# Decode of four early tiles moved behind the coefficients of another tile, with one product of the last tile moved between its row comparisons

## The chip, the cores and the metric

One core of a Trainium2 chip runs one launch of the kernel. The metric is the device time of that launch in microseconds; the time before is the median of three runs. TensorE is also called PE, VectorE DVE, ScalarE ACT, GpSimd POOL, and SP issues all DMAs.

## The reference

4096 tokens of width 256, in 64 sequences of 64, go through one layer:

```
x = x + tanh(g0) * cross_attention(layernorm(x), ctx)     # 16 heads of 16, causal, keys and values from ctx
x = x + tanh(g1) * retrieval_ffn(layernorm(x))

h    = W_down @ silu(W_up @ x + b_up) + b_down            # 256 -> 1024 -> 128
q    = (W_q @ h) in 2 x 8 heads of 64
sim  = q . keys                                           # 2 x 8 heads, 45 keys each
top 8 of each side, all 64 pair sums, top 8 of those      # 8 experts of 2048 per head, 64 slots per token
z    = silu((h . down_embed[expert]) * softmax(scores))
out  = sum over slots of z * up_embed[expert]
```

## The kernel before, in words

The tokens are cut into 32 tiles of 128. A tile goes through five stages, one per turn, and in a turn five tiles are in work at once: in turn i these are L = tile i (load, first norm), A = i-1 (attention, second norm), Fw = i-2 (dense part, similarities, top 8), B = i-3 (which experts and gates), Ct = i-4 (gather, coefficients, product with the up embeddings). So in turn 4, the first with all five, B is tile 1 and Ct tile 0. Turns 2 and 3 have an order of their own (`early`).

Each engine has one queue of instructions whose order is written out by hand in its `turn` function; between engines stand only semaphores. What an engine waits for holds everything behind it in its queue.

**How the retrieval is done.** Expert e is split in a row e mod 128 and a column e // 128. For each tile, TensorE first computes z, the product of h with all 2048 down embeddings. The wanted entries are picked from it by matmuls with one-hot matrices. fp32 is kept by splitting z in three bf16 parts: the top half of z, of zl = z - top (POOL L403) and zll = zl - top (POOL L376, in `rest`).

VectorE's steps, for a tile while it is Fw, then B, then Ct:

- as Fw: `best_keys` (L753: 16 maxima MAX8 L756, pair sums L759), `best_sums` (L778: 8 maxima L781), `searches` (L798: 16 pairs of match load and index search, L788, whose result is `topi`, released as top_i).
- as B: `best_numbers` (L792: 8 pairs, L795), `decode_keys` (L809: shift, mask, a cast L817, differences `dif` L820, comparison L823), `decode_picked` (L826: up to the row numbers r_h, L846), `gates_of_slots` (L763: softmax, and a cast of the column numbers L770), `hot_T` (L718: the two row comparisons L722, 128x4096 each, on rows that a DMA has spread over 128 partitions).
- as Ct: `columns` (L938, L943: the column comparison, released as hotc), `gathered` (L700: the picks L709), `gathered_sum` (L716), the tanh form of SiLU on the 64 values (L969 to L992), `coef_parts` (L724: six instructions L730, the three bf16 parts of the coefficients), `residual` (L803).
- for A: `scores_max` (L735, L737), `attended` (L857, writes oT at L860), `statistics2`, `norm2`; for L: `statistics`, `norm`.

From turn 5 on, the order of VectorE before is: columns, best_numbers and decode of B, gathered and scores_max, coef_parts, attended, best_keys, gates_of_slots, statistics, hot_T, statistics2, norm, half of best_sums, norm2, the rest of best_sums, searches, residual. In turn 4 alone best_numbers, decode and gates_of_slots of tile 1 stand between coef_parts and attended, and hot_T behind the searches.

TensorE in a full turn: up (L1128, with L1226 and L1229 between), values, gather 0 (L1094), scores (bias L1144, products L1149), gather 1 to 3, hidden (L1250), probs_T, dense (L1161), attend, similarity, dense, scatter 0 to 3 (L1115), output (L1213, which needs oT), slots_T (L1175: transposes of the gates), the last product (L1393), normed_T and inputs_T within it, and then the next turn. gather 0 needs hot_T's first half, zll and the residual of the tile before; gather 2 and 3 need the picks of gather 0 and 1. scores needs both groups of SiLU on ScalarE:

```
if Fw and Ct:
    Fw.wait(f"act{g}")
```

ScalarE in a full turn: copies of the turned inputs (L449), then

```
if B and 1 < B.t < TILES - 1:
    repeat_top(B)
if Fw and Ct:
    up_silu(0)
```

`repeat_top` (L588) waits for top_i of B, that is for the searches of the turn before, and writes `top_rep`. Behind it come SiLU (L456) of both halves with `masked_keys` (L512) between, the exponentials of attention (L487), `expert_exp` (L593, waits for dif), copies of z, of the similarities and of the coefficients (`coef_copy`, L496).

POOL in a turn: `rest` of B (once r_h is there), the power for L's norm (L386), the power for A's norm (L391), then zl of Fw (L403), which waits for the two norms. For tile 1 POOL also makes `top_rep` (L372).

SP in a turn (L309 to L340): the loads of x and ctx for L; once r_h of B is there, two stores of the row numbers, two loads that spread them over 128 partitions, and behind `hot_T` two DMA transposes, which scatter needs in the next turn; then the store of Ct's output.

## Time and profile before

| what | us |
|---|---|
| median of 3 runs | 1160.2 (1156.79 to 1160.84) |
| the profiled execution, its own time | 1154.66 |
| its span, first to last instruction | 1152.9 |
| busy: TensorE matmul, weight load | 1110.2, 997.2 |
| busy: VectorE, ScalarE, POOL | 992.9, 756.0, 331.0 |
| mean granted TensorE clock | 0.990 |

Times in rows count from the start of the span. A row of the timeline gives start, duration, engine, line, operation, written and read tiles with their shape, how many instructions it merges, and in brackets the engine's idle time before it with what ended it. A matmul's busy time is modelled, so the distance from one start to the next says more than the duration of one.

### The profile page before, as it was taken

Reading aid. Unit: us, or ns where it says so; the run is one execution under the profiler, and the core shown is the slowest. Engines: PE = TensorE matmul, PEld = TensorE weight load, DVE = VectorE, ACT = ScalarE, POOL = GpSimd, SP = SyncE. Lnnn points to the kernel's source line nnn. Section 1 sums busy time; section 2 is a strip of 40 time slices with the busy share of each in tenths; the row PEclk is TensorE's granted clock in tenths of the full one; section 3 lists DMA queues with packets and bytes.
Section 4 is the critical chain, followed back from the end, with each engine's and each line's share of the span. In section 5 each row is a group of like instructions: output and inputs, shape, how many; then the busy total and the mean of one; then the engine's idle time right before and its main releaser. Section 6 shows DMA issues by size and latency. Waiting matters only on the chain.

```text
span 1152.9 us, 48103 instructions
## 1 busy us (share of the span) xinstructions
PE 1110.2 (96%) x19196; PEld 997.2 (86%) x19196; DVE 992.9 (86%) x4244; ACT 756.0 (66%) x2582; POOL 331.0 (29%) x151
## 2 busy tenths in 40 slices
PE   6887999999999999999999999999999999999878
PEld 4777989898988899998989898989989888999867
DVE  3589988889888988988889988899898889998884
ACT  4774776666876666777666677666677766667411
POOL 4132133323223323223322322332322332321220
PEclk9998999999999999999999999999999999999989
DMA  9153665664466564456466456556545657544682
GB/s 210 36 134 97 160 160 101 147 154 119 124 160 127 121 160 126 126 145 160 96 152 149 123 125 160 130 118 159 132 124 141 160 89 158 147 123 119 154 191 46
DMA packets 304949, 154.54 MB, mean 134 GB/s; under 512 B 282735, under 2 KB 295895, under 8 KB 296535
## 3 DMA queue, kind: packets, MB, share of 16 engines
q1 hardware_dynamic: 304727, 151.47, 54.8%
q8 instruction: 153, 2.51, 0.9%
q14 instruction: 69, 0.57, 0.1%
HBM read 79.62 MB, written 4.72 MB: 73 GB/s over the span
## 4 chain that ended last, share of the span: by engine, by line
PE 89%; DVE 4%; DMA 2%; issue 2%; SPq 1%; ACT 1%; POOL 0%; DVEq 0%
PE bank L1393 19%; PE bank L1115 13%; PE bank L1094 13%; PE bank L1128 9%; PE bank L1161 9%; PE bank L1250 5%; PE bank L1169 3%; PE bank L1229 3%; PE bank L1213 3%; PE bank L1149 2%; PE bank L1187 2%; PE bank L1240 2%; PE bank L1264 2%; PE bank L1226 1%; PE bank L1268 1%
## 5 line engine op out<-in xcount | busy, mean ns | idle before, releaser
L1393 PE MATMUL bank<-ue,coef 128*128 128x256 f32 x1024 | 233.2, 382 | 1.4 <-ACT coef L449 1.4
L1393 PEld LDWEIGHTS bank<-ue,coef 128*128 128x128 f32 x1024 | 191.2, 192 | 25.4 <-ACT coef L449 1.6
L376 POOL TENSOR_TENSOR zll<-zl 128x2048 bf16<-128x2048 f32 x32 | 115.3, 3602 | 246.1 <-DVE r_h L846 246.0
L386 POOL TENSOR_TENSOR rstd<-veps,minus_half 128x1 f32<-128x1 f32 x32 | 66.1, 2067 | 411.8 <-DVE veps L868 411.8
L1094 PEld LDWEIGHTS bank<-z,hot_rT 128*128 128x128 bf16 x1984 | 150.2, 96 | 23.3 <-issue 22.3
L1115 PEld LDWEIGHTS bank<-uc,hot_r 128*128 128x128 bf16 x5952 | 152.7, 96 | 13.8 <-issue 10.1
L1115 PE MATMUL bank<-uc,hot_r 128*128 128x32 bf16 x5952 | 155.8, 177 | 8.6 <-issue 7.8
L487 ACT ACTIVATE P<-bank,smax 128x64 f32<-128x64 f32 x512 | 152.3, 350 | 8.5 <-DVE smax L737 4.7
L1094 PE MATMUL bank<-z,hot_rT 128*128 128x32 bf16 x1984 | 156.5, 177 | 0.8 <-DVE picked L709 0.8
L1094 PE MATMUL bank<-zll,hot_rT 128*128 128x32 bf16 x1984 | 155.6, 176 | 0.3 <-issue 0.3
L1094 PE MATMUL bank<-zl,hot_rT 128*128 128x32 bf16 x1984 | 155.6, 176 | 0.0
L1094 PEld LDWEIGHTS bank<-zll,hot_rT 128*128 128x128 bf16 x1984 | 150.4, 96 | 0.4 <-issue 0.4
L1094 PEld LDWEIGHTS bank<-zl,hot_rT 128*128 128x128 bf16 x1984 | 150.7, 96 | 0.0
L449 ACT ACTIVATE coef<-bank 128x512 f32<-128x512 f32 x128 | 76.4, 597 | 96.2 <-PE bank L1115 96.2
L730 DVE TENSOR_TENSOR uc<-hot_c,u_h 64x1024 bf16<-64x1024 bf16 x192 | 131.5, 685 | 3.3
L1161 PEld LDWEIGHTS bank<-hT,deT 128*128 128x128 f32 x1024 | 122.0, 192 | 7.1 <-issue 0.2
L403 POOL TENSOR_TENSOR zl<-z 128x2048 f32<-128x2048 f32 x32 | 115.3, 3602 | 44.4 <-DVE xn L892 20.7
L709 DVE TENSOR_TENSOR picked<-bank,hot_c 64x256 f32<-64x256 f32 x256 | 108.1, 422 | 19.9 <-PE bank L1094 8.6
L1161 PE MATMUL bank<-hT,deT 128*128 128x128 f32 x1024 | 125.1, 275 | 0.0
L1128 PE MATMUL bank<-xn2T,WupT 128*128 128x128 f32 x1024 | 124.8, 275 | 0.0
L487 ACT ACTIVATION_READ_ACCUMULATOR P<-bank,smax 128x1 f32 x512 | 124.6, 243 | 0.0
L1128 PEld LDWEIGHTS bank<-xn2T,WupT 128*128 128x128 f32 x1024 | 121.6, 192 | 2.3 <-issue 0.8
(162 smaller groups left out, 2164.8 us busy)
## 6 DMA issues: line engine op xcount, KB each, us to landing
hot_rT<-expert_rows SPq DMA_DIRECT2D x62, 1024.0 KB, 6.2
xt<-in_x SPq DMA_DIRECT2D x32, 128.0 KB, 2.5
out<-x1k SPq DMA_DIRECT2D x32, 128.0 KB, 2.1
ct<-in_ctx SPq DMA_DIRECT2D x32, 64.0 KB, 2.2
ue<-in_L_ffn_up_embed SPq DMA_DIRECT2D x1, 2048.0 KB, 13.7
z<-in_L_ffn_W_up SPq DMA_DIRECT2D x1, 1024.0 KB, 8.2
expert_rows<-r_h SPq DMA_DIRECT2D x64, 8.0 KB, 1.8
WupT<-expert_rows SPq DMA_DIRECT2D x1, 1024.0 KB, 4.7
```

Of the source, the lines that this page charges most:

```text
L376: nc.gpsimd.tensor_tensor(zll[:, zs, :, :], zl[:, zs, :, :], top_half(zl[:, zs, :, :]), ALU.subtract).then_inc(S["zll_ok"], 1)
L386: nc.gpsimd.tensor_tensor(rstd[:, :], veps[:, :], minus_half[:, :], ALU.pow).then_inc(S["rstd_ok"], 1)
L403: nc.gpsimd.tensor_tensor(zl[:, 1 - side, :, :], z[:, 1 - side, :, :], top_half(z[:, 1 - side, :, :]), ALU.subtract).then_inc(S["zl_ok"], 1)
L449: nc.scalar.activation(dst, src, ACT.Copy, scale=scale).then_inc(S[done], 1)
L487: last = nc.scalar.activation(P[:, h, :], bS[half][:, SEQ * n:SEQ * n + SEQ], ACT.Exp, bias=smax[:, h:h + 1], accum_out=rsum[:, h:h + 1])
L709: last = nc.vector.tensor_tensor(picked[rows, k % 2, :, :], (late_gather_banks if Ct.late else gather_banks)[k][rows, :].rearrange("s (q h ...
L730: last = nc.vector.tensor_tensor(uc[rows, n, :, C * half:C * half + C].rearrange("s q (c b) -> s q c b", b=2), hot_c[rows, :, :].rearrange ...
L1094: last = mm(bank[:, 32 * (q - 16 * k):32 * (q - 16 * k) + 32], (last_rT_parts if T.last else hot_rT_parts)[k // 2][:, q % (Q // 2), :], pa ...
L1115: last = mm(bank[:, 32 * (q - 16 * k):32 * (q - 16 * k) + 32], (last_r_parts if Ct.last else hot_r_parts)[k // 2][:, q % (Q // 2), :], uc[ ...
L1128: last = mm(bank[:, 128 * m:128 * m + 128], WupT[:, k, 128 * c:128 * c + 128], xn2T[:, k, :], start=(k == 0), stop=(k == 1))
L1161: last = mm(bS[n % 2][:, 128 * m:128 * m + 128], deT[:, R * c:R * c + R], hT[:, :], start=True, stop=True)
L1393: last = mm(bG0[:, 0:DM], coef[:, c, :, :].rearrange("r h q -> r (h q)"), ue[:, c, :], start=(c == 0), stop=(c == C - 1))
```

## The change

VectorE, turns 4 to 7 (B = tile 1 to 4; `late` in the diff): the decode of B goes behind coef_parts and attended. For tiles 1 and 2 that is all of best_numbers, decode_keys and decode_picked; for tile 3 best_numbers stays at the head of the turn, for tile 4 best_numbers and decode_keys. gates_of_slots follows the decode, best_keys and all of best_sums come behind norm2, and hot_T to the end of the turn, behind residual. attended now stands ahead of the decode in turn 4 as well.

POOL, in these turns: `rest` of B goes from the head of the turn to behind the two powers and waits for the row sums of Fw (best_v) too; zl of Fw then waits for hotc of B, which is the column comparison of the next turn.

ScalarE: expert_exp of tiles 1 to 3 goes between the second and third coef_copy. TensorE: slots_T goes into the last product, behind 8 of its 16 terms. In the turn in which the last tile is B, coef_parts(0) goes between the two row comparisons.

```diff
--- before.py
+++ after.py
@@ -231,6 +231,12 @@
                     self.eng.wait_ge(S[name], 16 * self.pair)
 
         DEPTH = 5
+
+        NUMBERS_AHEAD, KEYS_AHEAD, PICKED_AHEAD = 3, 4, 5
+
+        def decoded_behind(A, B, Ct):
+
+            return bool(A and B and Ct) and B.t < PICKED_AHEAD
 
         def one_turn(eng, turn, i):
 
@@ -378,7 +384,8 @@
             def turn(L, A, Fw, B, Ct, side):
                 if B and B.t == 1:
                     repeat_top(B)
-                if B and B.t > 0:
+                late = decoded_behind(A, B, Ct)
+                if B and B.t > 0 and not late:
                     B.wait("rh_ok")
                     rest(B, side)
                 if L:
@@ -398,6 +405,11 @@
                         A.wait("xn2_ok")
                     if L:
                         L.wait("xn_ok")
+                    if late:
+                        Fw.wait("best_v")
+                        B.wait("rh_ok")
+                        rest(B, side)
+                        B.wait("hotc")
                     if B and B.t == 0:
                         B.wait("hotrT1")
                     nc.gpsimd.tensor_tensor(zl[:, 1 - side, :, :], z[:, 1 - side, :, :], top_half(z[:, 1 - side, :, :]), ALU.subtract).then_inc(S["zl_ok"], 1)
@@ -632,7 +644,7 @@
                     exps(1)
                 if Fw:
                     hidden()
-                if A and B and Ct and Ct.t > 0:
+                if A and B and Ct and B.t >= KEYS_AHEAD:
                     expert_exp(B)
                 if Fw and Fw.last:
                     similarities(0)
@@ -661,13 +673,14 @@
                     z_copy(3)
                     if B:
                         keep_x1()
-                if Ct and Ct.t == 0:
-                    expert_exp(B)
                 if B and not A:
                     slots_sm()
                 if Ct:
                     coef_copy(0)
                     coef_copy(1)
+                if A and B and Ct and B.t < KEYS_AHEAD:
+                    expert_exp(B)
+                if Ct:
                     coef_copy(2)
                 if Ct:
                     coef_copy(3)
@@ -947,9 +960,14 @@
 
                 if Ct and not (B and B.last):
                     columns(Ct, cs)
-                if B and late_numbers(B) and Ct.t > 0:
-                    best_numbers(B)
-                    decode(B)
+                late = decoded_behind(A, B, Ct)
+                if B and late_numbers(B):
+                    if B.t >= NUMBERS_AHEAD:
+                        best_numbers(B)
+                    if B.t >= KEYS_AHEAD:
+                        decode_keys(B)
+                    if B.t >= PICKED_AHEAD:
+                        decode_picked(B)
                 if Ct:
                     gathered(0)
                 if A and (Ct or not Fw):
@@ -992,51 +1010,57 @@
                     nc.vector.tensor_tensor(u_h[:, 2, :, :], u_l[:, :].unsqueeze(2).to_broadcast([128, Q, 2]), u_h[:, 1, :, :], ALU.subtract).then_inc(S["uh3"], 1)
                     if B and B.last:
                         hot_T(0)
+                    coef_parts(0)
+                    if B and B.last:
                         hot_T(1)
-                    coef_parts(0)
                     coef_parts(1)
                     coef_parts(2)
-                if Ct and Ct.t == 0:
-                    best_numbers(B)
-                    decode(B)
+                if A:
+                    attended()
+                if late:
+                    if B.t < NUMBERS_AHEAD:
+                        best_numbers(B)
+                    if B.t < KEYS_AHEAD:
+                        decode_keys(B)
+                    decode_picked(B)
                     gates_of_slots()
-                if A:
-                    attended()
                 if A and not Fw:
                     copy_weights(dve, WDN[1])
                 if Fw and Fw.last:
                     hot_T(0)
                     hot_T(1)
                     columns(B, side)
-                if Fw and Ct:
+                if Fw and Ct and not late:
                     best_keys()
-                if A and B and Ct.t > 0:
+                if A and B and not late:
                     gates_of_slots()
                 if L:
                     statistics()
-                if A and B and Ct.t > 0:
+                if A and B and not late:
                     hot_T(0)
                     hot_T(1)
                 if A:
                     statistics2()
                 if L:
                     norm()
-                if A and Fw:
+                if A and Fw and not late:
                     best_sums(range(RH // 2))
                 if A:
                     norm2()
+                if late:
+                    best_keys()
                 if Fw:
-                    best_sums(range(RH // 2 if A else 0, RH))
+                    best_sums(range(RH // 2 if A and not late else 0, RH))
                     searches()
-                if Ct and Ct.t == 0:
-                    hot_T(0)
-                    hot_T(1)
                 if Fw and Fw.last:
                     decode(Fw)
                 if Ct and Ct.last:
                     residual(Tile(dve, Ct.t - 1), side)
                 if Ct and not (B and B.last) and not (Fw and Fw.last):
                     residual(Ct, cs)
+                if late:
+                    hot_T(0)
+                    hot_T(1)
 
 
             start(dve, turn, 0)
@@ -1373,7 +1397,7 @@
                 if A and not Fw:
                     for n in DE:
                         transpose_weights(n)
-                if A and B:
+                if A and B and not decoded_behind(A, B, Ct):
                     slots_T()
                 if Fw and Fw.last:
                     for k in range(4):
@@ -1385,6 +1409,8 @@
                     if Ct.t == 0:
                         pe.wait_ge(S["ue_in"], 16)
                     for c in range(C):
+                        if c == C // 2 and decoded_behind(A, B, Ct):
+                            slots_T()
                         if c == 3 * C // 4:
                             if A:
                                 normed_T()
```

## Rows read from the trace of the kernel before

**Rows 1.** TensorE's waits, 60 to 1060 us: line, waited for, us, times, longest.

```profile
PE bank L1213 <- DVE oT L860: 4.3, 1, 4.3
```

**Rows 2.** Timeline of TensorE, seven places: start us, us, engine, line, operation, tiles, count.

```profile
97.65 2.55 PE L1115 MATMUL bank<-uc,hot_r 128*128 128x32 bf16 x96
...
119.08 0.61 PE L1128 MATMUL bank<-xn2T,WupT 128*128 128x128 f32 x4
...
153.48 0.72 PE L1128 MATMUL bank<-xn2T,WupT 128*128 128x128 f32 x5
...
160.51 0.41 PE L1144 MATMUL bank<-causal,ident_h 64*64 64x512 bf16 x4
...
173.95 4.95 PE L1115 MATMUL bank<-uc,hot_r 128*128 128x32 bf16 x192
...
187.38 0.50 PE L1128 MATMUL bank<-xn2T,WupT 128*128 128x128 f32 x3
...
255.86 0.83 PE L1128 MATMUL bank<-xn2T,WupT 128*128 128x128 f32 x6
```

**Rows 3.** Timeline of VectorE, turn 4.

```profile
97.28 0.09 DVE L795 MATCH_VALUE_LOAD besti<-best,sums 128x8 f32 x1
...
102.88 0.21 DVE L765 TENSOR_REDUCE exs<-ex 128x8 f32<-128x64 f32 x1
...
103.24 3.48 DVE L770 CAST sm_in<-rc_i 128x128 f32<-128x128 uint32 x1
```

**Rows 4.** Timeline of POOL, turn 4.

```profile
103.04 3.60 POOL L376 TENSOR_TENSOR zll<-zl 128x2048 bf16<-128x2048 f32 x1 [18.11 <-DVE r_h L846]
```

**Rows 5.** Windows: stretch, us, busy of PE, PEld, DVE, ACT, POOL, PEclk, DMA, GB/s.

```profile
106.65:113.48 6.83, 5.98 (x15) 4.80 (x16) 6.59 (x38) 0.76 (x4) 1.33 (x3) 0.50 0.82 307
```

**Rows 6.** Timeline of VectorE, turn 6 (a steady one).

```profile
153.69 0.48 DVE L806 SCALAR_TENSOR_TENSOR x1k<-bank,gates,x1k 128x256 f32<-128x256 f32 x1 [1.78 <-PE bank L1393]
...
154.68 0.09 DVE L795 MATCH_VALUE_LOAD besti<-best,sums 128x8 f32 x1
...
156.37 0.19 DVE L812 TENSOR_SCALAR ab_i<-besti 128x64 uint32<-128x64 uint32 x1
...
156.70 0.23 DVE L817 CAST ab_h<-ab_i 128x128 bf16<-128x128 uint32 x1
...
157.70 0.69 DVE L830 TENSOR_TENSOR eq<-eq,top_rep 128x1024 bf16<-128x1024 bf16 x1
...
160.62 0.86 DVE L709 TENSOR_TENSOR picked<-bank,hot_c 64x256 f32<-64x256 f32 x2 [0.29 <-PE bank L1094]
...
161.86 1.29 DVE L737 TENSOR_REDUCE smax<-bank 128x8 f32<-128x512 f32 x2 [0.39 <-PE bank L1149]
...
173.77 0.42 DVE L860 TENSOR_TENSOR oT<-bank,rT 128x256 f32<-128x256 f32 x1
...
182.05 0.60 DVE L781 MAX8 best<-sums 128x8 f32<-128x64 f32 x4
...
186.10 0.20 DVE L788 FIND_INDEX8 topi<-top,sims 128x8 uint32<-128x45 f32 x1
```

**Rows 7.** Timeline of VectorE, the last turn but one.

```profile
1118.34 1.28 DVE L722 TENSOR_SCALAR deT<-deT,p_iota 128x4096 bf16<-128x4096 bf16 x1 [1.41 <-DMA deT<-expert_rows]
...
1119.54 4.21 DVE L730 TENSOR_TENSOR uc<-hot_c,u_h 64x1024 bf16<-64x1024 bf16 x6
```

**Rows 8.** Timeline of ScalarE, turn 6.

```profile
152.50 1.06 ACT L449 ACTIVATE top_rep<-topi 128x1024 bf16<-128x1024 uint32 x1
...
155.47 1.14 ACT L456 ACTIVATE up_act<-bank,bup_sb 128x128 f32<-128x128 f32 x4 [0.61 <-PE bank L1128]
...
156.94 0.38 ACT L449 ACTIVATE qT<-bank 128x256 f32<-128x256 f32 x1 [0.32 <-PE bank L1229]
```

**Rows 9.** Timeline of TensorE, the last turn but one.

```profile
1123.96 0.40 PE L1115 MATMUL bank<-uc,hot_r 128*128 128x32 bf16 x9 [1.66 <-issue]
```

**Rows 10.** The page's DMA issues: tiles, queue, operation, count, KB each, us to landing.

```profile
hot_rT<-expert_rows SPq DMA_DIRECT2D x62, 1024.0 KB, 6.2
```

More of the change, by code:

```diff
@@ L994, in turn @@
                         hot_T(0)
+                    coef_parts(0)
+                    if B and B.last:
                         hot_T(1)
-                    coef_parts(0)
                     coef_parts(1)
                     coef_parts(2)
-                if Ct and Ct.t == 0:
-                    best_numbers(B)
-                    decode(B)
-                    gates_of_slots()
                 if A:
                     attended()
+                if late:
[4 more added lines that the diff above has]
+                    decode_picked(B)
+                    gates_of_slots()
                 if A and not Fw:
```

## The prediction, made before the changed kernel was run

> **What bounds the kernel now.** TensorE is the busiest engine by the table of busy times, VectorE the next. So read TensorE's waits first, between 60 and 1060 us: one stands out, 4.3 us for oT, the scaled attention output (line 860) [rows 1]. Then its timeline, for the pace. I call the first matmul of L1128 the start of a turn. A steady turn takes 187.38 - 153.48 = 33.90 us; from the start of its scatter (L1115) to the next turn it is 187.38 - 173.95 = 13.43 [rows 2]. In turn 4, the first full one, the same stretch is 119.08 - 97.65 = 21.43 [rows 2]: 8.0 us too long. VectorE's rows say why: behind the coefficients it searches and decodes tile 1 from 97.28, and one small cast there takes 3.48 us [rows 3], because POOL's second subtraction runs from 103.04 to 106.64 [rows 4]. Only then comes oT. After that gap the clock is granted at 0.50 for 6.83 us [rows 5], which is part of the 8.0.
>
> **Turn 4: the gain.** oT moves ahead of the decode and needs only the coefficients (97.28) and a ScalarE copy, which the steady turn has ready at that point. POOL's subtraction now waits for the later row sums, so the cast is free of it, and the exponential no longer stands ahead of the first coefficient copies. The transposes of the gates go into the middle of the last product, some 9 us behind the scatter's start at the steady spacing, near 107; the gates are ready by 97.3 + 0.4 (oT) + 5.6 (numbers and decode, 97.28 to 102.88 [rows 3]) + 0.8 = 104.1. So TensorE runs the steady 13.43 and turn 5 starts at 97.65 + 13.43 = 111.1 instead of 119.08: **-8.0 us**.
>
> **Turns 5 to 7: what the moved decode makes late.** In a steady turn VectorE goes from oT (173.77) to the end of the row searches (186.10 + 0.20 = 186.30) in 12.5 us [rows 6]. A late turn adds numbers and decode, 5.6. It takes out the two row comparisons, now last: 2.4 (1.28 each, less the 0.1 by which such rows overlap [rows 7]). It adds 0.5 for four maxima (0.60 with the overlap) that today fill the wait for POOL's power at 182.05 [rows 6]. That makes 16.2. In turn 4 the searches end at 97.3 + 16.2 = 113.5, which is 2.4 after the new start of turn 5. Today they end 1.1 before a turn starts.
>
> Who waits for that? ScalarE: its copy of the row numbers, top_rep, stands ahead of both groups of SiLU, and the score bias (L1144) on TensorE needs the second group. From the copy (152.50) to the bias (160.51) are 8.0 us, of which 0.61 and 0.32 are waits for TensorE [rows 2, 8]: 7.1 without them. So the bias can start 2.4 + 7.1 = 9.5 into the turn; it is due at 160.51 - 153.48 = 7.0. TensorE stands for 2.4 us (the bias of the first half need not wait, hence the lower digit) where it never waits today. Turn 5 takes 33.9 + 2.4 against 153.48 - 119.08 = 34.4 today: **+1.9**.
>
> For turn 6: the coefficients end 20.3 into a turn (173.77 - 153.48), plus 16.2, less 33.9: the searches end 2.6 late, **+2.6**. With tile 3's numbers at the head (156.37 - 154.68 = 1.7 [rows 6]) they are 0.9 late in turn 7; with tile 4's keys there too (157.70 - 156.37 = 1.3) they are on time in turn 8.
>
> **Turns 7 and 8: POOL against the decode at the head.** POOL's first subtraction now waits for the column comparison of the next turn, and everything behind it on POOL with it. It lasts 3.6 us, as its second does [rows 4], and lies beside VectorE's work at the head. The picks run beside POOL's second pass today (both follow r_h) and take 0.86 [rows 6]; I take the number searches to be unhurt likewise. The cast of [rows 3] was held until such a pass ended. In turns 5 and 6 only unhurt work follows. In turn 7 the searches end at 0.9; the residual (0.4) follows, the row comparisons wait to 1.7 for POOL's other pass, which starts with the searches, and end at 4.1; the column comparison takes 0.6 (with the residual 154.68 - 153.69 [rows 6]), so POOL runs from 4.8 to 8.4. The decode's cast (156.70) waits for that; the keys end 1.0 later (157.70), the first pick 0.86 after: 10.3. The score maxima follow, which in a steady turn start at 161.86 - 153.48 = 8.4: 2.0 late, rounded up, the 0.9 included. In turn 8 POOL runs from 3.7 to 7.3, the rest of the decode is 3.6, the pick 0.86: 11.8, 3.4 late. Turns 7 and 8 take 67.8 + 2.0 + 3.4 = 73.2 against 255.86 - 187.38 = 68.5 today [rows 2]: **+4.7**. The held cast is the nearest row for all of the decode; the bounds for each hold are 0 and 3.6.
>
> **The clock.** The 4.3 us gap of turn 4 brought 6.83 us at half rate, at most 3.4 lost [rows 5]. The new gaps are 2.4, 2.6, two of about 1, and 2.5 with 0.9. In turns 5 and 6 a slower stretch only shortens the next wait for ScalarE. For turn 8, behind which TensorE is the bound again, I take **+1.0**, between 0 and 3.4, nearer 0 since the gap is shorter and split. The Trainium skill ("TensorE: Matmul & The Clock Gate", section What's actually happening) says that half rate is the default state and that activity lifts it. By that rule each new gap would be answered by a slow stretch, and the sum would be that of the second rival. The row at 106.65 agrees with the rule.
>
> **The tail.** In the last turn but one the second row comparison (L722, 1118.34) first waits 1.41 us for its DMA, and the three coefficient products come after it, 4.21 in all [rows 7]. One of the three, 4.21 / 3 = 1.4, now fills that wait and doesn't delay the comparison. TensorE waited 1.66 for the coefficients there [rows 9], so the whole comes off the end: **-1.4**. If the DMA lands earlier nothing is gained; that is the other bound.
>
> **Queues.** SP issues two stores of row numbers, two loads and two transposes per tile, now later for tiles 2 to 4; the output store and the next input loads stand behind them. Row numbers are ready at 20.3 + 0.4 + 5.6 = 26.3 into a turn, the comparison comes at about 37; a load lands 6.2 after its issue [rows 10]. The transposes move the same megabyte; at 6.2 each, one behind the other, from 5 into the next turn they end at 17.4, and the scatter wants them at 20.5. So both cost 0; were a transpose 40% slower the scatter would wait 2. POOL's powers for the norms are freed of the subtraction ahead of them: 0.
>
> **Sum.** -8.0 + 1.9 + 2.6 + 4.7 + 1.0 - 1.4 = +0.8 us. The profiled execution took 1154.66 (span 1152.9), so 1155.5 on that scale; the median shown is 1160.2, 0.5% above it, so **1161.0**. The wait of turn 4 is spread over turns 5 to 8 rather than removed.
>
> **Rivals.**
> (a) *Clearly faster.* The searches reach ScalarE in time, and POOL's pass doesn't hold the decode at the head. Then turn 5 takes 33.9, turns 6 and 7 nothing extra; turn 8 keeps 3.6 + 5.6 + 0.86 - 8.4 = 1.7: -8.0 - 0.5 + (67.8 + 1.7 - 68.5) - 1.4 = -8.9, 1151.3. For it: the table of waits names no wait for ScalarE's SiLU today. Against: the copy stands ahead of it by program order, and VectorE's order is written out. If only the first holds the sum is -4.2, if only the second -3.0: both within 0.5%. Chance of a gain over 0.5%: 0.22.
> (b) *Slower.* The clock. If the gaps of turns 7 and 8 are each answered as that of turn 4 was, 2 x 3.4 stand in place of 1.0: +0.8 + 5.8 = +6.6, 1166.8. It decides from the point where a gap of some 2 us is enough to lower the clock and fp32 products follow. For it: the row at 0.50, and the skill's rule. Against: these gaps are shorter than 4.3 and split, and bf16 gathers follow them. Chance 0.18.
> (c) *Transposes late.* Up to 2 us in some turn, partly inside waits already counted: +2, 1163. It belongs to the middle case.
> That the change doesn't do what it says is excluded: tiles 1 to 4 are exactly those below the bound that have all three neighbours.
>
> **Numbers.** The middle case, with one or the other part wrong, 0.60. 0.5% is 5.8 us, about what a measurement can tell from no change. So faster 0.22, same 0.60, slower 0.18. The range runs from just short of rival (a) to rival (b): 1152 to 1167, which leaves out a tenth at each end.
>
> **What the changed profile would show.** Right: no wait for oT (L860) in turn 4, no 0.50 clock near 107, turn 5 starting near 111; waits at L1144 for up_act of 2 to 3 us in turns 5 and 6; top_rep on ScalarE starting after the turn's first matmul; a cast at L817 of 2 to 3 us in turns 7 and 8, with a wait at L1094 for picked; turn 9 starting some 1 to 2 us later than 255.86, the gain spent; the last 40 us shorter by 1.4. Wrong: L1144 never waiting, or casts at 0.23 as now (then rival a); half rate in or after turn 7 over long L1250 and L1161 rows (rival b).

## The result, and the profile after

The changed kernel takes 1162.82 us (median of 20 runs, 1157.54 to 1167.08) beside 1158.37 for the kernel before on the same chip (20 runs, 1153.8 to 1163.07). The ratio is 1.0038, 95% interval 1.0021 to 1.0056: slower by 0.4%, inside the 0.5% called no change above (the interval ends just past it), and 4.4 us where 0.8 was forecast.

The profiled execution of the changed kernel was the slowest of its 20 (1167.08, span 1165.3), that of the kernel before (1154.66) near the fast end of its runs. So the profiles are 12.4 us apart, and have to be compared stage by stage. The windows of the kernel before, cut at the first matmul of turns 3, 5, 9 and 33 (columns as in [rows 5]; the mean granted clock is the third figure from the end, and 0.50 is half rate, 1.2 of 2.4 GHz):

```profile
53.88:119.08 65.20, 55.70 (x765) 48.21 (x764) 59.04 (x276) 40.20 (x148) 22.06 (x11) 0.92 0.39 102
119.08:255.86 136.78, 135.96 (x2390) 122.73 (x2388) 122.11 (x529) 94.99 (x325) 40.91 (x16) 1.00 0.63 146
255.86:1073.43 817.57, 814.63 (x14326) 735.59 (x14325) 730.87 (x3164) 569.52 (x1944) 242.92 (x95) 1.00 0.56 136
1073.43:1152.90 79.47, 63.30 (x1337) 58.29 (x1335) 58.01 (x208) 19.86 (x45) 10.80 (x3) 0.91 0.56 126
```

The same four stretches of the changed kernel:

```profile
55.04:113.67 58.63, 52.49 (x765) 46.23 (x764) 50.61 (x246) 39.44 (x147) 14.86 (x9) 0.94 0.40 106
113.67:264.14 150.47, 139.75 (x2390) 125.19 (x2389) 133.13 (x559) 95.76 (x325) 42.72 (x18) 0.97 0.60 135
264.14:1084.46 820.32, 815.22 (x14326) 735.76 (x14325) 731.24 (x3164) 569.49 (x1944) 242.96 (x95) 1.00 0.56 135
1084.46:1165.33 80.87, 65.24 (x1337) 59.60 (x1335) 57.94 (x208) 19.75 (x45) 10.80 (x3) 0.89 0.57 124
```

Turns 3 and 4 are 6.6 us shorter, turns 5 to 8 are 13.7 longer. The third stretch, which no edit touches, differs by 2.7; over the ten other kernels without extra work there it lay between 816.4 and 819.9, so most of this is scatter. The third figure behind the length is one to keep in mind: VectorE's busy time. It falls by 8.4 in turns 3 and 4 (59.04 to 50.61) and rises by 11.0 in turns 5 to 8 (122.11 to 133.13).

The table of TensorE's waits of the changed kernel, 100 to 300 us, against [rows 1] ("issue" means that the profile shows nothing that the engine waited for):

```profile
PE bank L1118 <- DVE picked L722: 4.6, 4, 2.9
PE bank L1168 <- issue: 3.8, 4, 1.6
PE bank L1168 <- ACT up_act L468: 2.3, 4, 0.6
```

The wait for oT is gone. In its place stand the gather (L1118, L1094 before), which waits for the picks, and the score bias (L1168, L1144 before), which waits for SiLU. They add up to 10.7 us, where the kernel before has 0.8 in turns 5 to 8: 9.9 of the 13.7 are such waits. The windows of turns 5 to 8, against the turn starts in [rows 2]:

```profile
113.67:150.23 36.56, 34.53 (x599) 30.96 (x598) 31.03 (x131) 23.76 (x81) 8.43 (x4) 0.95 0.54 123
150.23:186.76 36.53, 34.33 (x599) 30.77 (x598) 32.34 (x148) 23.76 (x81) 9.42 (x5) 1.00 0.65 136
186.76:223.61 36.85, 34.85 (x598) 30.98 (x597) 33.02 (x134) 23.70 (x81) 8.43 (x5) 1.00 0.57 131
223.61:264.14 40.53, 36.02 (x599) 32.47 (x598) 36.73 (x151) 24.55 (x82) 16.44 (x6) 0.92 0.66 148
```

Turn 5, ScalarE's timeline, against [rows 8]:

```profile
116.25 1.06 ACT L461 ACTIVATE top_rep<-topi 128x1024 bf16<-128x1024 uint32 x1 [3.45 <-DVE topi L801]
121.90 1.24 ACT L468 ACTIVATE up_act<-bank,bup_sb 128x128 f32<-128x128 f32 x4
```

And TensorE's, against the bias in [rows 2]:

```profile
122.20 0.40 PE L1168 MATMUL bank<-causal,ident_h 64*64 64x512 bf16 x2 [1.44 <-issue]
123.19 0.40 PE L1168 MATMUL bank<-causal,ident_h 64*64 64x512 bf16 x2 [0.58 <-ACT up_act L468]
```

The copy starts 2.58 into the turn, held 3.45 by the searches, and the bias pays 2.0. In turns 7 and 8 the bias still pays 0.9 each. Turn 8 is the dearest. VectorE's timeline there:

```profile
225.00 0.46 DVE L819 SCALAR_TENSOR_TENSOR x1k<-bank,gates,x1k 128x256 f32<-128x256 f32 x1
225.38 3.12 DVE L735 TENSOR_SCALAR hot_rT<-hot_rT,p_iota 128x4096 bf16<-128x4096 bf16 x2
228.42 0.68 DVE L956 TENSOR_TENSOR hot_c<-c_sm,col_iota 128x1024 bf16<-128x1024 bf16 x1
...
230.70 2.13 DVE L825 TENSOR_SCALAR ab_i<-besti 128x64 uint32<-128x64 uint32 x1
...
236.50 0.86 DVE L722 TENSOR_TENSOR picked<-bank,hot_c 64x256 f32<-64x256 f32 x2
```

POOL's timeline of the same stretch:

```profile
222.62 3.60 POOL L382 TENSOR_TENSOR zll<-zl 128x2048 bf16<-128x2048 f32 x1 [4.38 <-DVE best L794]
229.18 3.60 POOL L415 TENSOR_TENSOR zl<-z 128x2048 f32<-128x2048 f32 x1 [2.96 <-DVE hot_c L956]
```

And TensorE's, at the gather that waits longest:

```profile
237.51 0.18 PE L1118 MATMUL bank<-z,hot_rT 128*128 128x32 bf16 x1 [2.90 <-DVE picked L722]
```

VectorE is still searching when the turn begins (223.61): the residual starts at 225.00, 1.4 into it. Then come the row comparisons of tile 4, the column comparison, and numbers and decode of tile 5. The shift, 0.19 in [rows 6], ends with POOL's pass at 232.8. The first picks end 13.75 into the turn (237.36), and TensorE stands for 2.90. Half rate sets in during this wait, in the window 236.84 to 243.67:

```profile
236.84:243.67 6.83, 5.49 (x109) 5.41 (x110) 6.30 (x16) 4.85 (x32) 3.43 (x1) 0.50 0.56 133
```

The last turn but one, VectorE's timeline, against [rows 7]:

```profile
1127.81 1.38 DVE L743 TENSOR_TENSOR uc<-hot_c,u_h 64x1024 bf16<-64x1024 bf16 x2
1129.40 1.29 DVE L735 TENSOR_SCALAR deT<-deT,p_iota 128x4096 bf16<-128x4096 bf16 x1 [0.21 <-DMA deT<-expert_rows]
```

And TensorE's scatter, against [rows 9]:

```profile
1133.61 2.65 PE L1139 MATMUL bank<-uc,hot_r 128*128 128x32 bf16 x100 [0.25 <-issue]
1137.52 2.60 PE L1139 MATMUL bank<-uc,hot_r 128*128 128x32 bf16 x92 [1.26 <-issue]
```

The first product does fill the DMA's wait (1.41 became 0.21) and the gap ahead of the scatter falls from 1.66 to 0.25. But the scatter, whose 192 matmuls ran through in 5.15 before, now stops half way, for 1.26.

### The profile page after: what moved, and what is told of

Read it like the earlier page. It is cut to its first block, busy times and chain, and to the rows that moved or that the text cites. A ratio compares the mean times of both kernels' runs of the same rounds, so it can differ in the third digit from the quotient of the medians.

```text
span 1165.3 us, 48107 instructions
## 1 busy us (share of the span) xinstructions
PE 1114.9 (96%) x19196; PEld 1000.8 (86%) x19196; DVE 995.8 (85%) x4244; ACT 755.9 (65%) x2582; POOL 325.7 (28%) x151
## 4 chain that ended last, share of the span: by engine, by line
PE 79%; DVE 6%; issue 2%; ACT 1%; SPq 1%; DMA 1%; POOL 0%; DVEq 0%; ACTq 0%
PE bank L1419 16%; PE bank L1139 13%; PE bank L1118 12%; PE bank L1185 8%; PE bank L1152 8%; PE bank L1274 5%; PE bank L1193 3%; PE bank L1253 2%; PE bank L1237 2%; PE bank L1211 2%; PE bank L1173 2%; PE bank L1288 1%; PE bank L1264 1%; SPq L344 1%; PE bank L1292 1%
## 5 line engine op out<-in xcount | busy, mean ns | idle before, releaser
L393 POOL TENSOR_TENSOR rstd<-veps,minus_half 128x1 f32<-128x1 f32 x32 | 60.8, 1899 | 444.6 <-DVE veps L881 444.6
L1118 PEld LDWEIGHTS bank<-z,hot_rT 128*128 128x128 bf16 x1984 | 150.8, 96 | 30.2 <-issue 27.7
L1139 PEld LDWEIGHTS bank<-uc,hot_r 128*128 128x128 bf16 x5952 | 152.8, 96 | 15.2 <-issue 11.4
L1139 PE MATMUL bank<-uc,hot_r 128*128 128x32 bf16 x5952 | 156.2, 177 | 9.9 <-issue 9.7
L1118 PE MATMUL bank<-z,hot_rT 128*128 128x32 bf16 x1984 | 157.4, 177 | 7.2 <-DVE picked L722 7.2
L1118 PE MATMUL bank<-zll,hot_rT 128*128 128x32 bf16 x1984 | 156.5, 177 | 0.6 <-issue 0.6
L1118 PE MATMUL bank<-zl,hot_rT 128*128 128x32 bf16 x1984 | 156.5, 177 | 0.0
L1118 PEld LDWEIGHTS bank<-zll,hot_rT 128*128 128x128 bf16 x1984 | 151.0, 96 | 0.7 <-issue 0.7
L1118 PEld LDWEIGHTS bank<-zl,hot_rT 128*128 128x128 bf16 x1984 | 151.4, 96 | 0.0
## 6 DMA issues: line engine op xcount, KB each, us to landing
ue<-in_L_ffn_up_embed SPq DMA_DIRECT2D x1, 2048.0 KB, 12.4
```

The lines of the kernel that those rows point to most:

```text
L393: nc.gpsimd.tensor_tensor(rstd[:, :], veps[:, :], minus_half[:, :], ALU.pow).then_inc(S["rstd_ok"], 1)
L1118: last = mm(bank[:, 32 * (q - 16 * k):32 * (q - 16 * k) + 32], (last_rT_parts if T.last else hot_rT_parts)[k // 2][:, q % (Q // 2), :], pa ...
L1139: last = mm(bank[:, 32 * (q - 16 * k):32 * (q - 16 * k) + 32], (last_r_parts if Ct.last else hot_r_parts)[k // 2][:, q % (Q // 2), :], uc[ ...
```

## The experiments

All times of one row come from one profiled execution, medians and ratios from repeated runs (10 to 12 of each; 20 of changed, 8 of no_rows4 and only 2 of max_more) beside the kernel before (whose own median was 1157.2 to 1158.4 each time). "3-4" is the length of turns 3 and 4, "5-8" of turns 5 to 8, "VectorE" its busy time over both. Within turns 5 to 8, "half" is the time at a granted clock of 0.50 and "waits" the sum of TensorE's waits in the table of waits.

| kernel | median | ratio to before, 95% interval | 3-4 | 5-8 | VectorE | half | waits |
|---|---|---|---|---|---|---|---|
| before | | | 65.20 | 136.78 | 181.2 | 0 | 0.8 |
| changed | 1162.82 | 1.0038 (1.0021 to 1.0056) | 58.63 | 150.47 | 183.7 | 10.2 | 10.7 |
| tail_only | 1154.79 | 0.9982 (0.9963 to 1.0002) | 65.52 | 136.58 | 180.9 | 0 | 0.5 |
| early_only | 1166.88 | 1.0070 (1.0042 to 1.0098) | 57.66 | 154.20 | 183.8 | 23.9 | 9.4 |
| rep_later | 1158.14 | 1.0006 (0.9982 to 1.0031) | 58.60 | 149.62 | 183.9 | 13.7 | 8.5 |
| zl_later | 1158.76 | 1.0021 (1.0000 to 1.0041) | 58.67 | 149.57 | 180.5 | 17.1 | 8.0 |
| both_later | 1155.61 | 0.9982 (0.9959 to 1.0004) | 58.22 | 146.03 | 180.6 | 10.2 | 5.6 |
| pool_only | 1154.28 | 0.9979 (0.9954 to 1.0005) | 61.95 | 138.51 | 179.1 | 0 | 2.3 |
| one_late | 1153.99 | 0.9977 (0.9957 to 0.9998) | 58.41 | 143.41 | 178.6 | 10.2 | 3.9 |
| max_more | 1170.83 | 1.0103 (1.0059 to 1.0147) | 65.08 | 137.35 | 181.0 | 0 | 1.2 |
| no_rows4 | 1161.25 | 1.0028 (0.9990 to 1.0065) | 58.08 | 147.68 | 181.4 | 3.4 | 8.9 |
| pool_tail | 1154.43 | 0.9960 (0.9937 to 0.9983) | 61.24 | 139.68 | 179.0 | 3.4 | 2.2 |

Two readings of this table help with all that follows. Kernels with the same early tiles differ in 5-8 by up to 0.8 (before, tail_only, max_more) and 1.2 (pool_only, pool_tail), so smaller differences say nothing. And what a kernel's 5-8 has above the 136.8 of the kernel before is its additional waits plus a rest that goes with the time at half rate: the rest is 0.3 or less where there is none, 1.5 and 2.8 at 3.4, 3.5 to 4.5 at 10.2, and 5.1, 5.6 and 8.8 at 13.7, 17.1 and 23.9. By this the 13.7 of the changed kernel are 9.9 of waits and 3.8, most of it for the clock. How much half rate an execution has differs from one to the next, so for what an edit does to the chains the waits are the better column.

### The two parts of the change, each alone

tail_only is the kernel before with

```diff
                     if B and B.last:
                         hot_T(0)
+                    coef_parts(0)
+                    if B and B.last:
                         hot_T(1)
-                    coef_parts(0)
                     coef_parts(1)
```

> The kernel before with only the last tile's first coefficient product between its two row comparisons. Theory: the product fills a wait for a DMA, and the end comes 1.4 us earlier than before (1157 beside 1158.4). Rival: the scatter starts 1.4 earlier but then meets a second wait further on, as in the changed kernel, where a gap of 1.26 us stands inside the scatter, and the end stays where it was, or comes up to 2 us later when a slower clock follows.

early_only is the changed kernel with this edit undone.

> The changed kernel with the last tile's products as before. If the moved product gains 1.4 us, this is 5.8 above the kernel before (4.4 measured for the whole change, plus 1.4); if it gives nothing or costs something, 3 to 4.4 above.

The gap ahead of the last scatter, and the gap within it, in TensorE's timeline of tail_only (L1116 is the scatter):

```profile
1122.18 2.65 PE L1116 MATMUL bank<-uc,hot_r 128*128 128x32 bf16 x100 [0.16 <-issue]
1125.27 2.46 PE L1116 MATMUL bank<-uc,hot_r 128*128 128x32 bf16 x92 [0.44 <-issue]
```

1.66 became 0.16, and 0.44 came back half way. So the row gains 1.50 - 0.44 = 1.1; in the changed kernel it was 1.41 - 1.26 = 0.15. The medians point the same way and are larger: tail_only stands 2.4 below the kernel before, with an interval that just reaches no change, and the ratio of early_only, 1.0070, is 8.1 us above the kernel before where 5.8 were expected, and 0.0032 above that of the changed kernel (3.7 us), with intervals that meet. The last stretch as a whole does not show it: it takes 79.72 in tail_only and 79.47 in the kernel before, 77.8 to 81.0 in all kernels with the moved product and 79.4 to 82.9 in those without. So the tail part gains about 1 by its rows, 2 to 4 by the repeated runs, whose intervals are as wide, and the early tiles are the whole loss. What the second half of the scatter waits for has not been tried: the profile names only "issue", and early_only, without the moved product, has such a gap too (2.24).

### ScalarE's copy moved out of the way

rep_later is the changed kernel with

```diff
-                if B and 1 < B.t < TILES - 1:
+                if B and 1 < B.t < TILES - 1 and not decoded_behind(A, B, Ct):
                     repeat_top(B)
...
                     values(1)
+                if B and B.t > 1 and decoded_behind(A, B, Ct):
+                    repeat_top(B)
```

> The changed kernel with ScalarE's copy top_rep of tiles 2 to 4 moved from ahead of both SiLU groups to behind the values. Theory: late searches delay SiLU, and by it the score bias, through this copy. Then turns 5 and 6 fall from 36.6 and 36.5 us to 33.9, turn 7 by up to 0.9, and the whole is 5.3 to 6.2 below the changed kernel: 1 to 2 below the kernel before. Rival: the extra time of turns 5 and 6 is the clock, or VectorE that is late for the picks and maxima as well; then the waits move to the picks or the products lengthen, and the whole stays within 2 us of the changed kernel.

The windows of turns 5 to 7:

```profile
113.27:147.88 34.61, 33.98 (x599) 30.53 (x598) 31.29 (x133) 23.78 (x82) 8.43 (x4) 1.00 0.55 128
147.88:183.31 35.43, 34.37 (x599) 30.74 (x598) 32.28 (x146) 23.81 (x82) 9.42 (x5) 1.00 0.61 146
183.31:221.82 38.51, 36.16 (x598) 32.77 (x597) 33.02 (x134) 23.14 (x81) 8.42 (x5) 0.91 0.51 120
```

Turns 5 and 6 fell to 34.61 and 35.43, nearly as expected, and nothing is left of the waits at the bias in turns 5 to 7, 5.1 us. So the chain from the late searches by the copy to SiLU and the bias is shown. But 3.0 us came back in these turns as other waits, 1.7 of it for the picks, most in turn 7, which rose from 36.85 to 38.51, and all waits together fell only from 10.7 to 8.5. The four turns are 0.85 shorter, with 3.4 more at half rate. By the ratios the whole fell by 3.7 us (0.0032), between the 5.3 to 6.2 of the theory and the 2 of its rival, and further than these stages explain; the profile after, the slowest of its runs, is part of that.

### POOL's first subtraction moved out of the way

zl_later is the changed kernel with

```diff
-                        B.wait("hotc")
+                        if Fw.t < KEYS_AHEAD:
+                            B.wait("hotc")
+                        elif Fw.t < PICKED_AHEAD:
+                            Fw.wait("eq_ok")
+                        else:
+                            Fw.wait("rh_ok")
```

> The changed kernel with POOL's first subtraction of tile 4 started by the end of its key decode, and of tile 5 by its row numbers, instead of by the column comparison of the tile ahead. Theory: the shift (2.13 us in turns 7 and 8) falls to 0.2, the picks come 2 us earlier, TensorE's wait for them (0.77 in turn 7, 2.90 and 0.68 in turn 8) falls by about that, and the half rate behind the wait of turn 8 goes too: turn 7 from 36.9 to about 36, turn 8 from 40.5 to 35 to 37, so 4 to 6 below the changed kernel, level with the kernel before. Rival: the picks are late because the searches and the decode are late, POOL or not; then the shift is short but the waits stay and 1 us is gained at most.

VectorE's timeline in turn 8:

```profile
229.32 0.20 DVE L830 TENSOR_SCALAR ab_i<-besti 128x64 uint32<-128x64 uint32 x1
```

TensorE's waits for the picks in the same turn:

```profile
234.20 0.18 PE L1123 MATMUL bank<-z,hot_rT 128*128 128x32 bf16 x1 [0.97 <-DVE picked L727]
236.32 0.21 PE L1123 MATMUL bank<-z,hot_rT 128*128 128x32 bf16 x1 [0.77 <-DVE picked L727]
```

And the window of the slow clock:

```profile
235.49:242.32 6.83, 6.06 (x73) 6.00 (x71) 5.24 (x13) 4.86 (x33) 5.07 (x2) 0.50 0.57 134
```

The hold is gone (2.13 to 0.20) and the wait fell from 2.90 to 0.97. Turn 7 is 35.92, as expected. Yet turn 8 is 39.54, only 1.0 shorter, and 5.6 longer than a steady turn: the same 6.83 us of half rate came behind the small waits too. And turn 6, whose waits stayed as they were, took 37.67 instead of 36.53; this execution has half rate there as well:

```profile
157.33 0.63 PE L1173 MATMUL bank<-causal,ident_h 64*64 64x512 bf16 x2 [1.59 <-issue]
```

```profile
156.99:163.81 6.82, 6.12 (x140) 4.50 (x141) 3.53 (x8) 5.60 (x27) 2.07 (x1) 0.50 0.99 203
```

All waits of turns 5 to 8 fell by 2.7. By the ratios the whole fell by 2.0 us (0.0017), where 4 to 6 were expected.

### Both together

both_later is the changed kernel with the edits of rep_later and zl_later.

> The changed kernel with both edits: top_rep behind the values, and POOL's first subtraction of tiles 4 and 5 behind their decode. Theory of the prediction (two separate waits, each a cost of its own): turns 5 and 6 near 34, turn 7 near 35, turn 8 near 37, the whole 6 to 8 below the changed kernel and 3 below the kernel before. Second theory (VectorE's queue is the second bound; in turn 8 it is busy for 36.7 us where a steady turn needs 30.5, so what turn 4 puts off is paid there whatever waits): the turns 5 to 8 together still take some 9 to 11 us more than in the kernel before, less the 2 us by which the shift was held in two turns, and the whole is within 3 us of the kernel before.

The windows of turns 7 and 8:

```profile
181.34:218.89 37.55, 35.52 (x598) 32.04 (x597) 31.09 (x134) 22.91 (x81) 8.42 (x5) 0.95 0.50 123
218.89:258.22 39.33, 36.70 (x599) 33.14 (x597) 35.40 (x151) 24.71 (x82) 16.43 (x6) 0.91 0.69 155
```

The four turns took 34.57, 34.58, 37.55 and 39.33: 9.3 above the kernel before, and 4.4 below the changed kernel, with the same 10.2 at half rate. TensorE's waits fell by 5.1, about the sum of the 2.2 and 2.7 of the single edits, and by the ratios the whole stands 6.5 below the changed kernel (0.9982 beside 1.0038), about the sum of 3.7 and 2.0. So the two waits are separate costs and the gains add up, as the first theory has it; the whole falls in its 6 to 8 too. The stages don't: turns 7 and 8 are some 2.4 longer each than it expected, and the 9.3 that are left fit the second theory. But that theory's cause is not shown here. In turn 7 VectorE is busy for 31.09, only 0.6 more than in a steady turn, and the turn takes 37.55; TensorE waits for 2.0 there, and 3.4 of the turn are at half rate.

### VectorE's slack ahead of its searches

max_more is the kernel before with 16 more maxima for tiles 8 to 27 (`spare` is a tile of its own):

```diff
                 def searches():
+                    if 8 <= Fw.t < 28:
+                        Fw.wait("best_v")
+                        for n in range(2 * RH):
+                            nc.vector.max(spare[:, n, :], sums[:, n % RH, :, :].rearrange("p a b -> p (a b)"))
```

> The kernel before with 16 more row maxima on VectorE (2.2 us by the rows of eight in 1.1) ahead of the row searches in each of 20 steady turns; their results are used by nothing. It measures VectorE's slack. If VectorE can take in 3.4 us per turn (33.9 less 30.5 busy), nothing changes. If its queue has only the one idle gap of 0.38 and the 1.1 us by which its searches end ahead of a turn, each turn takes 0.7 to 1.8 us more, 14 to 36 in all.

The stretch from turn 9 to turn 33:

```profile
255.01:1089.85 834.84, 822.64 (x14327) 739.64 (x14326) 770.25 (x3484) 569.68 (x1944) 242.97 (x95) 1.00 0.55 133
```

VectorE's busy time rose by 39.4 (770.25 - 730.87), 1.97 a turn, and the stretch by 17.3 (834.84 - 817.57), 0.86 a turn; the median of the whole, 1170.83, is 13 higher. So VectorE takes in 1.1 us a turn here (1.97 - 0.86), not the 3.4 by which it is idle (33.9 less 30.5).

Two rows of this stretch say who pays, one of ScalarE's and one of TensorE's waits; neither stands in the same table of the kernel before:

```profile
ACT top_rep L450 <- DVE topi L789: 36.7, 20, 2.0
```

```profile
PE bank L1149 <- ACT up_act L457: 8.6, 16, 0.6
```

It is the chain of turns 5 and 6 again: in each of the 20 turns the copy waits for the searches, and behind it SiLU and the bias are late. The searches, which ended 1.1 to 1.6 ahead of a turn, now end 0.5 to 1.1 into it. So the 1.1 is by how much the searches can slip before the bias waits for the copy. It is not VectorE's room in general: VectorE itself still waits for the scores by up to 1.0 a turn, and what it could take in with the copy out of the way was not tried.

### Tile 1 alone late

one_late is the changed kernel with

```diff
-        NUMBERS_AHEAD, KEYS_AHEAD, PICKED_AHEAD = 3, 4, 5
+        NUMBERS_AHEAD, KEYS_AHEAD, PICKED_AHEAD = 2, 2, 2
...
-                        B.wait("hotc")
+                        Fw.wait("rh_ok")
```

> The changed kernel with tile 1 alone decoded behind the coefficients (and POOL's first subtraction of tile 2 behind that tile's row numbers); from turn 5 on everything stands as in the kernel before. If VectorE's queue is what is paid, turn 5 pays at once: VectorE is busy for some 36 us there, turn 5 takes 38 to 40 and turns 6 to 8 about 34 each, so turns 5 to 8 take 141 to 143 (136.8 before, 150.5 in the changed kernel), and with the 6.6 to 7.5 us gained in turns 3 and 4 the whole is 1 to 4 below the kernel before: the ladder over four tiles is then not only useless but costs some 8. If spreading helps, as the steps over tiles 1 to 4 suppose, this is worse than the changed kernel: turn 5 over 45.

```profile
112.29:152.64 40.35, 37.05 (x598) 33.22 (x597) 36.50 (x163) 24.70 (x82) 17.42 (x6) 0.87 0.69 158
152.64:187.22 34.58, 34.15 (x599) 30.78 (x598) 30.57 (x132) 23.73 (x82) 10.22 (x4) 1.00 0.56 129
```

This window of turn 5 looks like that of turn 8 above: VectorE busy for 36.5, the turn 40.35. From turn 6 on VectorE needs its 30.6 again and the turns are steady. Turns 5 to 8 take 143.4, a little over the 141 to 143 expected and 7.1 less than in the changed kernel, at the same 10.2 of half rate; the waits are 6.8 less. Part of this is the freed shift (0.20 in turn 5), since the edit takes POOL's subtraction out of its way too; both_later, which is spread over four tiles without the hold and with the copy moved, takes 2.6 more than this. By this difference most of the 7.1 is the hold and the copy, met in several turns; no run parts the two from the spreading itself. But turns 3 to 8 together are only as long as in the kernel before (201.8 beside 202.0), and the ratio of 0.9977 is about that of tail_only (0.9982), whose product this kernel also moves: putting off tile 1 gains nothing that shows.

### The row comparisons taken out of turn 8

no_rows4 leaves out most of tile 4's row comparisons. It is the changed kernel with

```diff
+                    if B.t == 4:
+                        rT = rT[:, 0:1, 0:1]
                     nc.vector.tensor_scalar(rT, rT, p_iota[:, 0:1], None, ALU.is_equal).then_inc(S[f"hotrT{part}"], 1)
```

> The changed kernel in which tile 4's two row comparisons (the ones that VectorE does at the head of turn 8) compare one element per partition instead of 4096, so that tile 4's gather works on wrong rows: that part of the computation is left out. It takes 2.5 us of work, and the 0.6 by which the first was held, out of VectorE's queue in turn 8 and changes nothing else. If turn 8 is as long as VectorE's queue (36.7 us busy of 40.5), it falls by 2.5 to 3.1, to about 37.5, and the picks start that much earlier. If it is as long as it is because of POOL's subtraction, which still starts by the column comparison, or because of the clock, the shift is held as long or longer and turn 8 stays within 1 us of 40.5.

The window of turn 8:

```profile
220.63:258.20 37.57, 34.91 (x598) 31.21 (x597) 34.41 (x151) 24.51 (x82) 16.43 (x6) 1.00 0.76 162
```

The shift in VectorE's timeline:

```profile
225.39 2.13 DVE L827 TENSOR_SCALAR ab_i<-besti 128x64 uint32<-128x64 uint32 x1
```

And the first wait for the picks in TensorE's timeline:

```profile
232.19 0.18 PE L1120 MATMUL bank<-z,hot_rT 128*128 128x32 bf16 x1 [0.57 <-DVE picked L722]
```

Turn 8 is 37.57 as expected, although the shift was held for 2.13 as before. The waits for the picks fell from 2.90 and 0.68 to 0.57 and 0.76, 2.25 less, and the clock stayed at 1.00 all the turn; the rest of the 3.0 came with the full rate. VectorE is busy for 34.41 instead of 36.73. So the work that VectorE has ahead of the picks is part of what makes turn 8 long, beside the hold, which stayed. That the half rate went with the wait is so in this one execution; by the ratio (1.0028 beside 1.0038, intervals that overlap) the whole does not tell.

### Only the held cast of turn 4

pool_only is the kernel before with

```diff
                 if B and B.t > 0:
-                    B.wait("rh_ok")
+                    B.wait("p_ok" if B.t == 1 else "rh_ok")
                     rest(B, side)
```

> The kernel before with one edit: in turn 4 POOL's second subtraction of tile 1 waits for the finished gates instead of the row numbers, so that the cast of the column numbers (3.48 us, held until the subtraction ended) comes ahead of it; nothing is put off on VectorE. If VectorE's queue is what is paid for, this takes 3.3 us out of it for good: turn 4 falls from 43.6 to about 40.3 us, turn 5 and later stay as before, the whole is 3 us below the kernel before, and up to 3.4 more if the wait that is left (about 1 us for oT) brings no half rate. If the held cast was only the visible end of something else, turn 4 stays within 1 us.

VectorE's timeline of turn 4:

```profile
104.27 0.18 DVE L770 CAST sm_in<-rc_i 128x128 f32<-128x128 uint32 x1
...
106.95 2.02 DVE L759 TENSOR_TENSOR sums<-top 128x512 f32<-128x512 f32 x1
```

POOL's and TensorE's rows beside it, one fence each:

```profile
104.83 3.60 POOL L376 TENSOR_TENSOR zll<-zl 128x2048 bf16<-128x2048 f32 x1 [19.71 <-DVE sm_in L774]
```

```profile
105.26 1.93 PE L1213 MATMUL bank<-WoT,oT 128*128 128x256 f32 x4 [1.06 <-DVE oT L860]
```

The cast takes 0.18 instead of the 3.48 of [rows 3], and TensorE waits for oT 1.06 instead of 4.3. Turns 3 and 4 fall by 3.2. But the pass now holds the pair sums (2.02; 0.69 where no pass runs), and turn 5, which was expected to stay, takes 1.2 more: of the 3.3 that the cast lost, 1.3 is lost elsewhere. Turns 3 to 8 are 1.5 shorter in this execution, and 1.1 in pool_tail, which has the same edit. One word changed on POOL's queue leaves 2.4 us by the ratio and 3.6 by the medians, though the interval reaches to nothing.

### The two gains together

pool_tail is pool_only with the edit of tail_only.

> The two single edits that stood below the kernel before, together: POOL's second subtraction of tile 1 behind the finished gates, and the last tile's first product between its row comparisons. Their medians were 3.6 and 2.4 us below the kernel before (of 0.9979 and 0.9982); they lie at different ends of the launch and nothing connects them, so 4 to 6 below, a ratio near 0.996. If one of them was the scatter of the runs, 2 to 3.

1154.43 beside 1157.89, ratio 0.9960 (0.9937 to 0.9983): 4.6 us by the ratio, as expected, and 3.5 by the medians, just short of it. It is below the kernel before by more than its interval, and its interval does not meet that of the changed kernel.

## Why the prediction was right, and where it was not

**The number** held (1161.0 forecast, 1162.8 measured, in the range), and so did the case: the wait of turn 4 came back in turns 5 to 8. That the two numbers lie so close is in part luck. The forecast added 0.8 to a median of three runs, 1160.2, which stands 1.8 above that of the 20 runs; the change itself was 4.4.

**Turn 4, -8.0.** oT follows the coefficients, the output product has no wait, and the half rate near 107 is gone. From the scatter to turn 5 TensorE takes the steady 13.43 as forecast (113.67 - 100.24), 8.0 less:

```profile
100.24 4.96 PE L1139 MATMUL bank<-uc,hot_r 128*128 128x32 bf16 x192
```

Turns 3 and 4 together are 6.6 shorter, and 7.5 in early_only, where turn 5 starts at 111.07 as forecast. What is missing lies ahead of the scatter, where a gather of turn 4 waits 1.94 for its picks and half rate follows (0.50 from 86.65). That is not the change: tail_only, whose early tiles are those of the kernel before, has the same wait (2.03) and half rate from 83.78, and the stretch from its scatter is 20.33 instead of 21.43.

**Turns 5 and 6, +1.9 and +2.6.** Measured +2.2 (36.56 - 34.40) and +2.6 (36.53 - 33.90), by the chain named: late searches, top_rep, SiLU, bias. rep_later shows it.

**Turns 7 and 8, +4.7, and the clock, +1.0.** This is the step that failed in size: measured 77.4 - 68.5 = +8.9. Two terms were too small. TensorE's waits in the two turns are 6.4, where I had 5.4: the searches of turn 7, which I had "on time in turn 8", ended 1.5 into it, so the bias paid 0.9 there too, and the first picks ended 13.75 into the turn, not 11.8. The first row comparison was held by POOL's second pass (3.12 for the pair, not 2.4). The hold itself was there, 2.13 twice, on the shift ahead of the cast I named; zl_later, without it, has the first picks at 11.82, so the 11.8 is what lateness alone makes. The larger miss is the clock: the wait of 2.90 brought 6.83 us of half rate, at most 3.4 lost, and 3.1 of the two turns are in no named wait, where I took 1.0 as nearer none. Of the second rival, the half for turn 8 came true; the half for turn 7 did not. Nor did half rate answer each new gap, as the prediction read from the rule that it quotes: none came in turn 6 after 1.61 and 0.58, and the rule as quoted does not say which gaps count. Turn 9 starts at 264.14, 8.3 later than before and not 1 to 2; 1.2 of this lies ahead of turn 3.

**The first rival** (clearly faster) needed searches in time and no hold; the bias waits of turns 5 and 6 and the 2.13 of the shift exclude both.

**The mechanism** held in its main lines. The waits are those of the chains it named, they are 9.9 of the 13.7, and taking two of them away gains about the sum of both. What the prediction did not have is what stands behind a wait: in rep_later 3.0 of the 5.1 taken from the bias came back as other waits, 1.7 of it for the picks, which the same decode makes late. VectorE's busy time over turns 3 to 8 is 179 to 184 in every kernel, and what leaves turn 4 (8.4) arrives later (11.0). It is tempting to say that VectorE's queue alone sets the length of turns 5 to 8. no_rows4 shows that its work counts at the head of turn 8, but turn 7 of both_later is 3.4 longer than before with 0.6 more work, and max_more pays by ScalarE's copy, so as a rule for these turns it isn't shown.

**The tail, -1.4.** The gap ahead of the scatter fell by 1.4 as worked out, but the sum took it as the end's. A second gap half way gives back 0.3 to 0.6 in most kernels, 1.26 in the profile after and in no_rows4. The last stretch was 1.4 longer in the profile after, where 1.4 shorter was forecast, at a clock of 0.89 instead of 0.91.

**The queues** of SP cost nothing that shows. Late transposes (the third rival) name no wait of turns 5 to 8, where L1139 waits 0.2 at most.

## What to carry over

Work that is put off on a busy engine comes back: 8.4 us of VectorE left turn 4 and 11.0 arrived in turns 5 to 8, where the engine behind it had no slack. So follow the results that become late to the engine that waits for them; here a copy at the head of ScalarE's queue turned 2.5 us of late searches into 2 us of waits of TensorE within the same turn. An idle share is not room for work: VectorE was idle for 10% of a turn, but work added ahead of its searches was free only for the 1.1 us by which they could slip. Add a known amount of work at the place in question, and read from the waits who pays. Look for time that an instruction loses while it is held (3.48 us for a cast of 0.18) before reordering around it, and look what is held instead afterwards: here that gave back 1.3 of 3.3. And putting off the decode of four tiles in steps cost 7 us more than putting off that of one, most of it by the two chains that both_later takes away.

## What was not expected of the hardware

POOL's 3.60 us pass held a 128x64 shift of integers (2.13 instead of 0.19), a 128x512 addition of pair sums (2.02 instead of 0.69) and a row comparison (3.12 for two), each until about its end. Beside it the number searches and the picks from PSUM ran at their usual 0.21 and 0.86. The Trainium skill ("SBUF — State Buffer", section Who interferes with whom) says that a VectorE instruction with two inputs in SBUF contends with a GpSimd instruction that reads SBUF, that copies, casts and scalar operations in a two-port mode contend with GpSimd too, the later one being fully blocked, and that others with at most one such input do not. The rows agree for the held instructions and for the picks, which have one input in PSUM. The searches name two tiles and were not held; whether they read both at a time no row shows.

Half rate came behind waits far shorter than the 4.3 us of [rows 5]: 6.83 us of it after waits of at most 0.97 in turn 8 of zl_later, none in turn 8 of no_rows4 after 0.57 and 0.76. And the wait of 1.59 in turn 6 of zl_later, with 6.83 us of half rate from 156.99 on, has a twin in the same turn of the changed kernel, where the clock stayed at 1.00:

```profile
158.93 0.40 PE L1168 MATMUL bank<-causal,ident_h 64*64 64x512 bf16 x2 [1.61 <-issue]
```

So neither the length of a gap nor the sum of a few tells whether the clock falls.
